# Reordering the rounds of a mixture-of-experts stage: rows turned first, gathers issued ahead of scatters

### Which function is being tuned?

```python
x = x + attention(layernorm(x))          # 16 heads, causal
xf = layernorm(x).reshape(-1, 256)       # 8192 rows
logits = xf @ Wr + br
topk_w, topk_idx = jax.lax.top_k(logits, 2)          # 2 of 8 experts
gate = scatter(softmax(topk_w))
h = relu(einsum('th,ehf->etf', xf, W1) + b1)         # 256 -> 512
y = einsum('etf,efh->eth', h, W2) + b2               # 512 -> 256
x = x + einsum('te,eth->th', gate, y)
```

### What was edited?

On GpSimd a round issues gather(u+5) ahead of scatter(u). PE turns unit u+2 before the first layer of unit u+1 and not after it, and ACT and DVE take their work of a round in the matching order. The normalised rows `xn` get two buffers. The second layer's sums go to the unused half of the row buffer, and the tile `y` is gone. `add_rows` of the first two units of the second pass moves one unit further back. `room`, which is unchanged, is:

The diff, cut to its core:

```diff
-        xn = sb("xn5", [P, PAIR, C])
-        y = sb("y", [P, PAIR, C])
+        xn = sb("xn5", [P, 2, PAIR, C])
...
             for u in range(UNIT_COUNT):
-                scatter(u)
                 ahead = u + ROWBUFS - 1
                 if ahead < PASS_UNITS or PASS_UNITS + EARLY_ROWS <= ahead < UNIT_COUNT:
                     gather(ahead)
                 elif ahead < UNIT_COUNT:
                     gather_first_half(ahead)
+                scatter(u)
                 if u == PASS_UNITS - 1:
...
             def normalise(u):
-                if u:
-                    act.wait_ge(x_turned, u)
+                if u >= 2:
+                    act.wait_ge(x_turned, u - 1)
...
             normalise(0)
+            normalise(1)
             high_rows(0)
-            normalise(1)
             high_rows(1)
+            normalise(2)
             copy_high(1, es[1])
+            copy_low(1, es[1])
             high_hidden(0, 0)
             high_hidden(0, 1)
-            copy_low(1, es[1])
-            normalise(2)
             for u in range(UNIT_COUNT):
...
                 if u + 2 < UNIT_COUNT:
+                    high_rows(u + 2)
+                if u + 3 < UNIT_COUNT:
+                    normalise(u + 3)
+                if u + 2 < UNIT_COUNT:
                     copy_high(u + 2, es[u % 2 + 2])
+                    copy_low(u + 2, es[u % 2 + 2])
                 if u + 1 < UNIT_COUNT:
                     high_hidden(u + 1, 0)
-                if u + 2 < UNIT_COUNT:
-                    high_rows(u + 2)
-                    copy_low(u + 2, es[u % 2 + 2])
-                if u + 1 < UNIT_COUNT:
                     high_hidden(u + 1, 1)
-                if u + 3 < UNIT_COUNT:
-                    normalise(u + 3)
...
+            def spare_half(u):
+                return slice(C, 2 * C) if u < PASS_UNITS else slice(0, C)
+
             def add_second_bias(u, e):
                 dve.wait_ge(y_summed, u + 1)
-                if u:
-                    dve.wait_ge(z_made, PAIR * u)
-                nc.vector.tensor_tensor(out=y[:, :, :], in0=ps_y[u % 2][:, :].rearrange("p (t c) -> p t c", t=PAIR),
+                nc.vector.tensor_tensor(out=rows[:, u % ROWBUFS, :, spare_half(u)],
+                                        in0=ps_y[u % 2][:, :].rearrange("p (t c) -> p t c", t=PAIR),
...
-            def finish(u, e):
+            def finish_rows(u):
                 k = u - PASS_UNITS
-                if 0 < k <= LAGGING:
-                    add_rows(u - 1)
-                add_second_bias(u, e)
-                if not 0 <= k < LAGGING:
+                if k == LAGGING or k == LAGGING + 1:
+                    add_rows(u - LAGGING if k == LAGGING else u - 1)
+                    add_rows(u - 1 if k == LAGGING else u)
+                elif not 0 <= k < LAGGING:
                     add_rows(u)
...
                 if u:
-                    finish(u - 1, before)
+                    add_second_bias(u - 1, before)
                 before = es[u % 2]
+                if u + 2 < UNIT_COUNT:
+                    low_rows(u + 2)
+                if u:
+                    finish_rows(u - 1)
                 if u + 1 < UNIT_COUNT:
                     add_bias(u + 1, es[u % 2 + 1], 0)
                     add_bias(u + 1, es[u % 2 + 1], 1)
                     low_hidden(u + 1, 0)
-                if u + 2 < UNIT_COUNT:
-                    low_rows(u + 2)
-                if u + 1 < UNIT_COUNT:
                     low_hidden(u + 1, 1)
...
             turn_rows(0)
+            turn_rows(1)
             first_layer(0)
-            turn_rows(1)
             for u in range(UNIT_COUNT):
...
+                if u + 2 < UNIT_COUNT:
+                    turn_rows(u + 2)
                 if u + 1 < UNIT_COUNT:
                     first_layer(u + 1)
-                if u + 2 < UNIT_COUNT:
-                    turn_rows(u + 2)
                 second_layer(u, es[u % 2])
```

More of the change, by code:

```diff
@@ L1754, in normalise @@
                 act.wait_ge(gathered[u % ROWBUFS], rows_landed(u))
-                if u:
-                    act.wait_ge(x_turned, u)
+                if u >= 2:
+                    act.wait_ge(x_turned, u - 1)
                 for t in range(PAIR):
-                    last = nc.scalar.activation(xn[:, t, :], rows[:, u % ROWBUFS, t, 0:C], ACT.Identity,
+                    last = nc.scalar.activation(xn[:, u % 2, t, :], rows[:, u % ROWBUFS, t, 0:C], ACT.Identity,
                                                 scale=lists[:, u % LISTS, t, 2:3].bitcast(F32),
@@ L1847, in add_rows @@
                 for t in range(PAIR):
-                    nc.vector.scalar_tensor_tensor(out=rows[:, u % ROWBUFS, t, C:2 * C], in0=y[:, t, :],
+                    nc.vector.scalar_tensor_tensor(out=rows[:, u % ROWBUFS, t, C:2 * C],
+                                                   in0=rows[:, u % ROWBUFS, t, spare_half(u)],
                                                    scalar=lists[:, u % LISTS, t, 1:2].bitcast(F32),
@@ L1867, in _ @@
             dve.wait_ge(bias_made, 1)
+            low_rows(1)
             add_bias(0, es[0], 0)
@@ L1870, in _ @@
             low_hidden(0, 0)
-            low_rows(1)
             low_hidden(0, 1)
@@ L1882, in _ @@
                     low_hidden(u + 1, 0)
-                if u + 2 < UNIT_COUNT:
-                    low_rows(u + 2)
-                if u + 1 < UNIT_COUNT:
                     low_hidden(u + 1, 1)
-            finish(UNIT_COUNT - 1, before)
+            add_second_bias(UNIT_COUNT - 1, before)
+            finish_rows(UNIT_COUNT - 1)
         @block.tensor
@@ L1897, in turn_rows @@
                         at = a * UNIT + t * P
-                        last = nc.tensor.transpose(ps_x[u % 2][:, at:at + P], xn[:, t, a * P:(a + 1) * P],
+                        last = nc.tensor.transpose(ps_x[u % 2][:, at:at + P], xn[:, u % 2, t, a * P:(a + 1) * P],
                                                    ident[:, :])
```

### What does the profiler show before the change?

The page is one execution under the profiler, slowest core; times in us unless marked ns, Lnnn a source line. Parts: engine busy times, 40 slices in busy tenths (PEclk is TensorE's granted clock), DMA queues, the critical chain, the costliest instruction groups (busy, mean ns, idle before and its releaser), DMA issues. The chain is left out here.

```text
span 2672.2 us, 47837 instructions
## 1 busy us (share of the span) xinstructions
PE 2363.9 (88%) x16491; PEld 1383.8 (52%) x16491; DVE 2052.9 (77%) x4914; ACT 1735.8 (65%) x2837; POOL 904.6 (34%) x1153
## 2 busy tenths in 40 slices
PE   6886699998999999999999999999879459998998
PEld 6774333333333333333333333333256259998998
DVE  3775988988988799888889888983058537776776
ACT  3663167776777677777777777776745247776775
POOL 1443021221121112112112112112127757777785
PEclk7997599999999899999999999997989779999999
DMA  3777724234135044144144144101079323333442
GB/s 140 257 262 224 118 45 72 48 69 102 39 55 87 28 64 85 32 64 75 42 63 82 36 64 80 37 8 31 20 260 300 98 63 127 119 110 101 128 124 81
DMA packets 150177, 256.70 MB, mean 96 GB/s; under 512 B 74847, under 2 KB 93953, under 8 KB 141748
## 3 DMA queue, kind: packets, MB, share of 16 engines
q1 hardware_dynamic: 115168, 162.88, 27.3%
q0 software_dynamic: 31680, 83.41, 9.7%
q10 hardware_dynamic: 3092, 7.36, 1.6%
HBM read 148.35 MB, written 110.53 MB: 97 GB/s over the span
## 5 line engine op out<-in xcount | busy, mean ns | idle before, releaser
L865 ACT ACTIVATE prob<-ps_s 128x512 f32<-128x512 f32 (+5 forms) x1620 | 1078.7, 714 | 481.9 <-PE ps_s L963 479.2
L888 DVE TENSOR_REDUCE maxes<-ps_m 128x2 f32<-128x1024 f32 x768 | 914.0, 1221 | 127.9 <-PE ps_m L1004 124.4
L963 PE MATMUL ps_s<-q_st,k_st 50*128 50x512 f32 (+3 forms) x2560 | 612.4, 414 | 77.4 <-ACT prob L865 56.8
L1004 PE MATMUL ps_m<-k_st,q_st 48*128 48x512 f32 (+3 forms) x2560 | 608.2, 446 | 72.9 <-DVE maxes L888 39.1
L814 POOL TENSOR_SCALAR_AFFINE_SELECT prob<-prob 128x256 f32<-128x256 f32 x512 | 204.1, 408 | 1360.2 <-ACT prob L865 1228.0
L984 PE MATMUL ps_o<-prob,v_sb 128*17 128x512 f32 (+3 forms) x5120 | 620.9, 559 | 1.4 <-ACT prob L865 0.7
L1004 PEld LDWEIGHTS ps_m<-k_st,q_st 48*128 48x128 f32 x2560 | 276.1, 193 | 535.5 <-DVE maxes L888 256.5
L892 DVE CUSTOM_DVE_ANT_0 junk<-ps_m,causal 128x128 f32<-128x128 f32 (+3 forms) x1024 | 453.0, 484 | 43.9 <-PE ps_m L1004 42.3
L963 PEld LDWEIGHTS ps_s<-q_st,k_st 50*128 50x128 f32 x2560 | 320.8, 191 | 307.8 <-ACT prob L865 229.5
L94 PE MATMUL ps_hidden<-x_hi,first_lo 128*128 128x256 f32 x624 | 178.3, 286 | 5.1 <-ACT first_lo L1750 3.6
L94 PE MATMUL ps_out<-experts_hi,h_lo 128*128 (+1 forms) x624 | 182.7, 293 | 0.0
(11 more groups left out here) (188 smaller groups left out, 3281.7 us busy)
## 6 DMA issues: line engine op xcount, KB each, us to landing
parts_dram<-parts SPq DMA_DIRECT2D x64, 512.0 KB, 3.8
q_st<-parts_dram SPq DMA_DIRECT2D x84, 256.0 KB, 9.0
k_st<-parts_dram SPq DMA_DIRECT2D x84, 256.0 KB, 18.2
v_dram<-v_out SPq DMA_DIRECT2D x16, 544.0 KB, 5.5
xin<-in_L_attn_x SPq DMA_DIRECT2D x16, 512.0 KB, 6.1
ffn_raw<-in_L_ffn_W POOLq DMA_DIRECT2D x32, 256.0 KB, 5.2
y_dram<-y_sb SPq DMA_DIRECT2D x64, 128.0 KB, 2.0
split_hi<-ffn_hi POOLq DMA_DIRECT2D x16, 512.0 KB, 3.2
```

The source lines that it names most:

```text
L865: last_exp = nc.scalar.activation(prob[:, at:at + n, lo:TB], bank[:, 0:n, lo:TB], ACT.Exp, scale=DH ** -0.5)
L888: return nc.vector.tensor_reduce(maxes[:, 2 * pair:2 * pair + 2, qt, kc], bank[:, :, :], AX.X, ALU.max)
L963: mm = nc.tensor.matmul(ps_s[k % 2][:, i, lo:TB], k_st[half(h % 2, ROWS), w % BUFS, h // 2, kt * P:(kt + 1) * P], q_st[half(h % 2, ROWS), ...
L1004: mm = nc.tensor.matmul(ps_m[slot][:, i, 0:wide], q_st[half(i, STACK), w % BUFS, pair, qt * P:(qt + 1) * P], k_st[half(i, STACK), w % BUFS ...
```

### What were the times without the change?

| what | value |
|---|---|
| median of three runs | 2670.64 us (2669.53 to 2692.93) |
| the profiled execution | 2674.09 us, its span 2672.2 us |
| PE busy over the span | 2363.9 us (88%) |
| DVE busy | 2052.9 us (77%) |
| ACT busy | 1735.8 us (65%) |
| POOL (GpSimd) busy | 904.6 us (34%) |
| first and last turning of rows in the expert stage | begin at 2160.5 and 2650.5 us |

### Did it help?

The kernel now needs 4.1% more time.

The change made the kernel slower: 2777.35 us (median of 10 runs, 2765.91 to 2790.75) against 2666.6 us for the kernel before (median of 10 runs, 2655.33 to 2692.93). The ratio is 1.0414, with a 95% interval of 1.0376 to 1.0452.

What follows compares the result with a forecast made beforehand. TensorE (PE) set the pace before, with GpSimd nearly as full; a landing wait on GpSimd adds 1.54 us a unit in about 72 rounds, 111 us, plus some 3 us at the change of pass: 114 us, 2785 us, range 2705 to 2860.

Steps and rivals of the forecast that it cites:

- PE sets the pace, and GpSimd is nearly as full: Expert stage before: PE busy all of every 40 us window but one hole; four GpSimd issues fill a 6.16 us unit.
- The size of the wait: GpSimd, each unit: standing until the scatter just issued lands adds 1.3 us counted from issue start, 2.5 us from its end.
- Stretched issues shrink by at most 0.8 us: GpSimd, each unit: issues taking 1.5 and 1.2 us may shrink to the fastest, 1.02 us, saving at most 0.8 us.
- 7.7 us a unit, chosen between those bounds: Expert stage: a unit was taken to last 7.7 us after the change, against 6.16 us before.
- 114 us forecast: Expert stage: total growth, from 111 us recurring and some 3 us more at the change of pass.
- the 1.54 us taken: GpSimd in the expert stage: time added to each unit, in about 72 of 78 rounds.
- the 111 us forecast: Expert stage: the recurring part, 1.54 us more a unit in about 72 of 78 rounds.
- The hole at the change of pass: PE's idle hole of about 9.4 us: reordering and longer lag shorten it by 0 to 5 us; the sum adds some 3.
- The new order on ACT, DVE and PE has no recurring wait to remove: Expert stage: reordering, double xn and sums in the row buffer can, with the longer lag, shorten only the change-of-pass hole.

### Why was the prediction right?

The forecast was 2785 us, slower, and the kernel took 2777.35 us. The main cause is the one that it named: gather(u+5) issued directly behind scatter(u-1) has to wait until that scatter lands, since the two use the same row buffer. In the changed kernel GpSimd waits 163.3 us in 68 waits for scatters to land, against 0.6 us before, and a unit takes about 7.6 us instead of 6.16. Three runs bear it out. The gather moved ahead of the scatter, alone, in the kernel before: 2768.48 us, ratio 1.0379. The same order with gathers four units ahead and not five, so that the scatter waited for is a round old: 2667.13 us, ratio 1.001. The whole change with a seventh row buffer, which does the same for it: 2665.09 us, ratio 0.999.

Step by step:

- *PE sets the pace, and GpSimd is nearly as full.* Right. Before, PE was busy 40.00 of 40 us and a unit took 6.16 us, with four issues and gaps of 0.30 us on GpSimd filling it. With so little slack any new wait on GpSimd shows in the time.
- *The size of the wait: 1.3 us more if landing counts from the start of an issue, 2.5 us if from its end.* It came out between, 2.1 us more (waits of 2.4 us on average in place of 0.30). Landing counts from the start (2.44 us, of which the issue itself takes 1.0), but the next gather begins only 0.78 us after the landing. On average the idle time is 2.5 us behind scatters of the first pass and 2.3 us behind those of the second (2.54 and 2.21 us in two units looked at). The Trainium skill, page "DMA: Bandwidth & Descriptors", section "Anatomy of one DMA — SWDGE (gpsimd) path", gives a DMA issued from GpSimd a fixed part of about 2.0 us, mostly the receipt of the last write, and adds the bytes at 436e3 a us. By that page an estimate for the scatter of 128 rows of 2 KB is 2.6 us and of 1 KB 2.3 us; the trace, with medians of 2.8 and 2.6 us to landing in the two passes, agrees within 0.3 us.
- *Stretched issues shrink by at most 0.8 us.* Right: over the stage the issues of GpSimd took 365.6 us before and 327.8 us after, 0.5 us a unit less; the shortest ones are 0.97 to 1.02 us.
- *7.7 us a unit, chosen between those bounds.* Measured 7.6 us: 21 issues in 40 us. The stage grew from 490.0 to 597.3 us, 107.3 us, against 114 us forecast. The bounds allowed from 0.5 us (1.3 less 0.8) to 2.5 us more a unit, and the 1.54 us taken was a choice and not a sum, so that the total came this close is in part luck: PE's waits at the change of pass grew by 9.6 us where 3 us were put down, and the 98 us or so that are left for the recurring part, an estimate by subtraction, are less than the 111 us forecast.
- *The hole at the change of pass shortens by 0 to 5 us, or costs some 3 us more.* Mis-sized. PE's waits there grew from 9.4 us to 19.0 us in two pieces. GpSimd's timeline of the changed kernel shows the second piece:

```profile
2482.62 0.96 POOL L1691 DMA_INDIRECT rows<-pairs_dram,lists  x1 [0.30 <-issue]
2493.56 1.26 POOL L1716 DMA_INDIRECT out<-rows,lists  x1 [9.98 <-DVE rows L1848]
2495.12 1.00 POOL L1716 DMA_INDIRECT out<-rows,lists  x1 [0.31 <-issue]
2498.34 0.99 POOL L1691 DMA_INDIRECT rows<-pairs_dram,lists  x1 [2.21 <-DMA out<-rows,lists]
```

  The first scatter of the second pass stood 9.98 us for the sums that the longer lag puts off, and the next gather stood behind it. The landing wait is not most of it: with the seventh buffer PE still idled 16 us at the change of pass. In all runs with the longer lag the longest wait of a second-pass scatter for its sums was 7.6 to 10.0 us, in those without it 2.5 to 4.1 us; but the lag always came together with the new order and was not tried by itself.
- *The new order on ACT, DVE and PE has no recurring wait to remove.* Right, by the run with a seventh row buffer: the rest of the change, freed of the landing wait, is worth a ratio of 0.999 (0.9958 to 1.0021).
- *What the prediction did not see:* that this new order can close a loop of its own. With the whole change and scatters first again the kernel still took 2772.36 us, because normalise(u+3), which waits for a gather, now stands ahead of the relu on ACT, and the relu stands ahead of the sum that the scatter, and the gather behind the scatter, wait for: 15.45 us for two units in the stretch read. With normalise moved behind the relu as well, it took 2720.73 us, so this loop carried about half of that kernel's cost; how the other half divides stays open, since that run has a new wait of its own. By the trace, issuing gathers first lengthens that loop to three units, 5.9 us each by estimate, and puts the landing wait in its place. So either part makes the kernel some 4% slower alone, and both together make it 4.1% slower: the costs do not add up.

### What carries over to other kernels?

When an issue is moved ahead of another in a ring of buffers, count how old the event is that it waits for: one round of distance hid a landing of 2.8 us (0.6 us of waits in the whole stage), and with none GpSimd stood 2.4 us in each unit. Changing the distance by one, or adding one buffer, separates the order of the issues from the wait. And where undoing a suspect does not bring the time back, look for a second loop before dropping the suspect: follow from one issue to the next of its kind and divide by the units that lie between.

### What was not expected of the hardware?

PE's granted clock, as a share of 2.4 GHz, was 1.00 in the ordinary windows of 40 us before and 0.91 to 1.00 in those after. In windows of 2 us it fell from 1.00 to its lower level (0.50, 1.2 GHz) at about 2333 us, after PE had been busy only 0.76 and 0.66 us in two of them, and was back at 1.00 by 2342 us. Gaps on PE alone did not always bring it down: with the gather moved ahead of the scatter and nothing else changed, PE idled more in the same 40 us and kept 1.00. PE's busy time over the span rose by 31.6 us (2363.9 to 2395.5), though it runs the same 16491 matmuls. Together with 75.5 us more of waits (53.5 and 42.8 against 17.2 and 3.6) this makes 107.1 us, the stage's growth. The lower clock did not set the pace. Two windows of the changed kernel, and behind them the first one again with the gather moved alone, which made the kernel 3.8% slower (us; busy us and instructions of PE, its weight loads, DVE, ACT and POOL; clock, DMA share, GB/s):

```profile
2310.00:2350.00 40.00, 35.72 (x273) 34.80 (x273) 23.66 (x42) 23.32 (x36) 21.55 (x21) 0.91 0.30 98
...
2590.00:2630.00 40.00, 34.72 (x282) 33.13 (x280) 22.73 (x41) 23.85 (x38) 21.20 (x21) 1.00 0.33 100
...
2310.00:2350.00 40.00, 31.82 (x260) 30.81 (x260) 24.57 (x41) 23.40 (x38) 22.48 (x21) 1.00 0.32 104
```

POOL issues 21 instructions in all three, at a clock of 0.91 and of 1.00: PE only fills with slower matmuls a part of the time that it would otherwise wait.
